# Rounding the next segment's tokens in four steps of the scan instead of one

**Profile.** How to read it: one execution, slowest core, us unless ns; L and a number is a source line. 1 busy time by engine, 2 the same in 40 slices (tenths; PEclk the granted TensorE clock), 3 DMA queues, 4 the chain that set the end, 5 groups by cost and what they waited for, 6 DMA issues and landing times. The chain is left out here.

```text
span 3081.2 us, 120443 instructions
## 1 busy us (share of the span) xinstructions
PE 2654.4 (86%) x48945; PEld 1485.8 (48%) x48945; DVE 2534.7 (82%) x7599; ACT 2066.1 (67%) x4309; POOL 1766.1 (57%) x1988
## 2 busy tenths in 40 slices
PE   5887999999999999872340899999999999999998
PEld 2342333333333333372230566666666666666666
DVE  5688999999998999576706789988988888888987
ACT  5786999999999999720000666766666666676665
POOL 5883222222222222241063788888888888888887
PEclk9997999999999999985655999999999999999999
DMA  4675434444434443093023000000000000000000
GB/s 133 202 245 156 93 88 92 95 108 93 91 92 95 106 94 89 23 311 89 0 44 90 10 11 6 9 11 11 11 11 11 11 11 11 4 11 11 11 8 11
DMA packets 173600, 200.99 MB, mean 65 GB/s; under 512 B 31152, under 2 KB 134512, under 8 KB 172784
## 3 DMA queue, kind: packets, MB, share of 16 engines
q1 hardware_dynamic: 170480, 191.87, 24.0%
q0 software_dynamic: 2560, 1.35, 0.4%
HBM read 125.10 MB, written 67.24 MB: 62 GB/s over the span
## 5 line engine op out<-in xcount | busy, mean ns | idle before, releaser
L851 ACT ACTIVATE at_pA<-at_ps 128x512 f32<-128x512 f32 x1024 | 551.9, 615 | 55.5 <-DVE at_ps L903 48.9
L912 DVE CUSTOM_DVE_ANT_0 at_junk<-at_ps,w_cmask 128x512 f32<-128x512 f32 (+3 forms) x1024 | 463.1, 485 | 100.5 <-PE at_ps L754 92.9
L903 DVE TENSOR_TENSOR at_ps<-at_ps,w_ratio 128x128 f32<-128x128 f32 (+3 forms) x1024 | 450.9, 491 | 2.0 <-PE at_ps L748 0.5
L720 POOL TENSOR_SCALAR_AFFINE_SELECT at_pB<-at_pB 128x128 f32<-128x128 f32 x256 | 74.8, 292 | 637.4 <-ACT at_pB L857 635.1
L857 ACT ACTIVATE at_pB<-at_ps 128x512 f32<-128x512 f32 (+1 forms) x768 | 379.7, 532 | 52.9 <-PE at_ps L761 47.0
L2004 POOL TENSOR_TENSOR sc_rb<-sc_rb,v_sin 128x512 f32<-128x512 f32 x256 | 326.7, 1276 | 53.5 <-DVE sc_ra L2262 53.5
L2040 PE MATMUL sc_ps<-sc_xT,v_wqkv 128*128 128x512 f32 x512 | 293.8, 657 | 3.0 <-PEq L56 1.4
L748 PE MATMUL at_ps<-at_aq,at_ak 72*128 72x512 bf16 x1024 | 277.7, 387 | 0.5 <-DVE at_mx L912 0.2
L761 PE MATMUL at_ps<-at_bq,at_bk 75*128 75x512 bf16 (+3 forms) x1024 | 265.8, 302 | 1.5 <-ACT at_pB L857 0.9
L781 PE MATMUL at_ps<-at_pA,at_v 128*32 128x512 f32 x2048 | 261.3, 605 | 1.2 <-ACT at_oT L840 1.2
L1999 POOL TENSOR_TENSOR sc_sk<-sc_ee,sc_relu 128x512 f32<-128x512 f32 x128 | 167.9, 1312 | 143.5 <-ACT sc_ee L2200 143.5
(11 more groups left out here) (319 smaller groups left out, 6088.8 us busy)
## 6 DMA issues: line engine op xcount, KB each, us to landing
parts_scratch<-fr_parts SPq DMA_DIRECT2D x64, 384.0 KB, 4.1
at_bk<-parts_scratch SPq DMA_DIRECT2D x192, 96.0 KB
at_ak<-parts_scratch SPq DMA_DIRECT2D x192, 96.0 KB
v_scratch<-fr_v SPq DMA_DIRECT2D x32, 352.0 KB, 4.5
at_v<-v_scratch SPq DMA_DIRECT2D x32, 352.0 KB, 3.5
at_bq<-parts_scratch SPq DMA_DIRECT2D x128, 64.0 KB
at_aq<-parts_scratch SPq DMA_DIRECT2D x128, 64.0 KB
on_scratch<-at_on SPq DMA_DIRECT2D x32, 256.0 KB, 2.2
```

The source lines that it names most:

```text
L851: act.activation(pA[:, n % A_RING, j * S:(j + 1) * S], src, ACT.Exp).then_inc(exped, 1)
L903: dve.tensor_tensor(src[:, 0:wide], src[:, 0:wide], W["ratio"][:, S - wide:S], ALU.mult).then_inc(tilted, 1)
L912: ins = dve.tensor_tensor_reduce(junk[:, P * j * (j + 1) // 2:P * (j + 1) * (j + 2) // 2], src[:, col:col + wide], W["cmask"][:, S - wide: ...
```

**Timings so far.**

| | before |
|---|---|
| time, median of 3 runs | 3086.09 us (3084.91 to 3090.39) |
| profiled execution, its own time | 3082.91 us |
| its span | 3081.2 us |
| PE (TensorE) busy | 2654.4 us, 86% |
| DVE (VectorE) busy | 2534.7 us, 82% |
| ACT (ScalarE) busy | 2066.1 us, 67% |
| POOL (GpSimd) busy | 1766.1 us, 57% |
| mean granted TensorE clock | 0.932 of full speed |

**Task.**

```python
def fake_quant_fp8(t):
    amax = jnp.max(jnp.abs(t))
    scale = 448.0 / jnp.maximum(amax, 1e-12)
    q = (t * scale).astype(jnp.float8_e4m3fn).astype(jnp.float32)
    return q / scale

def step(carry, inp):                       # one segment of 32 tokens, 16 heads of 64
    mem, z = carry
    q_s, k_s, v_s, qn_s, kn_s = inp         # q, k rotated; v; q, k not rotated
    scores = jnp.where(mask, einsum('bhnd,bhmd->bhnm', q_s, k_s) * SCALE, -jnp.inf)
    sdpa = einsum('bhnm,bhmd->bhnd', softmax(scores), v_s)
    sq = elu(qn_s) + 1
    num = einsum('bhnk,bhkv->bhnv', sq, mem)
    den = einsum('bhnk,bhk->bhn', sq, z)[..., None]
    out = beta * num / (den + 1e-6) + (1 - beta) * sdpa        # q's recall and its division
    sk = elu(kn_s) + 1
    prev_v = einsum('bhnk,bhkv->bhnv', sk, mem) / einsum('bhnk,bhk->bhn', sk, z)[..., None]
    mem = mem + einsum('bhnk,bhnv->bhkv', sk, v_s - prev_v)
    z = z + sk.sum(axis=2)
    return (mem, z), out

xn = layernorm(x)
x = x + scan_of(step, xn * ln_g + ln_b) @ w_out \
      + einsum('bsd,od->bso', fake_quant_fp8(xn), fake_quant_fp8(weight)) + bias
```

**Patch.** The four rounding instructions of a segment, until now one after the other in step 5 of eight, are issued one each in steps 4, 5, 6 and 7, at the same place of the step (after the scores' subtraction, in front of the division of q's recall). The turning of the rounded tokens and its copy out of PSUM move from step 6 to step 7. The preparation of the first segment, ahead of the loop, keeps the old form.

```diff
--- before.py
+++ after.py
@@ -1874,6 +1874,19 @@
             wait_h(pool, j)
             pool.tensor_tensor(hb[:, j % 2], ht[:, j % 2], V["bias"][:].unsqueeze(1).broadcast_to([P, BG, D]), ALU.add).then_inc(G["hb_d"], 1)
 
+        def round_piece(dve, link, n, k):
+            v, m = flat(tq[:]), flat(mq[:])
+            if k == 0:
+                wait(dve, "tq_d", n)
+                link(dve.tensor_scalar(m.bitcast(I32), v.bitcast(I32), 0x7F800000, None, ALU.bitwise_and))
+            elif k == 1:
+                link(dve.tensor_scalar(m, m, Q_LEAST, Q_ROUND, ALU.max, ALU.mult))
+            elif k == 2:
+                link(dve.tensor_tensor(v, v, m, ALU.add))
+            else:
+                wait(dve, "xqt", n - 1)
+                dve.tensor_tensor(flat(xq[:]), v, m, ALU.subtract).then_inc(G["xq_d"], 1)
+
         def round_fp8(dve, link, n):
             wait(dve, "tq_d", n)
             wait(dve, "xqt", n - 1)
@@ -1936,6 +1949,7 @@
 
         PT = PER * PAIRS
         STEPS = PT + 6
+        ROUND, TURN_Q = 4, 7
         inside = lambda p: 0 <= p < PT
         starts = range(0, PT, PAIRS)
 
@@ -1960,7 +1974,7 @@
                     user(("k", s), "rp", 2 * s + 2)
                 for j in at_step(s, 5):
                     user(("x", j), "xt_c", j)
-                for j in at_step(s, 6):
+                for j in at_step(s, TURN_Q):
                     user(("xq", j), "xqt_c", j)
                 if s - 13 in starts:
                     user(("y", (s - 13) // PAIRS), "ydone", (s - 13) // PAIRS + 1)
@@ -2309,8 +2323,9 @@
                             moments(dve, link, j)
                         for j in at_step(s, 2):
                             shifts(dve, j)
-                        for j in at_step(s, 5):
-                            round_fp8(dve, link, j)
+                        for k in range(4):
+                            for j in at_step(s, ROUND + k):
+                                round_piece(dve, link, j, k)
                         p = s - 2
                         if inside(p):
                             wait(dve, "qr_s", p + 1)
```

**After the run.** New time over old: 0.9848, so faster.

| | before | after |
|---|---|---|
| time, median of 4 runs each | 3088.24 us (3084.91 to 3094.23) | 3043.35 us (3037.45 to 3046.19) |
| ratio to before | 1 | 0.9848, 95% interval 0.9833 to 0.9862 |
| profiled execution: its own time, its span | 3082.91 us, 3081.2 us | 3040.86 us, 3039.0 us |
| VectorE busy | 2534.7 us | 2537.3 us |
| TensorE busy | 2654.4 us | 2637.5 us |

The kernel is 44.9 us faster, 3.0 us for each of the 15 segments, where 28 us were forecast. VectorE is as busy as before; TensorE is 17 us less busy with the same matmuls, and that is the first hint.

The account below looks back on a forecast made before the run. Bound: the scan's steps, in which VectorE and TensorE release each other. Per segment 3.3 - 0.5 - 0.5 - 0.4 = 1.9 us, 15 times 28 us, gave 3058 us, range 3045 to 3072; faster 0.92.

Parts of the forecast that it names:

- VectorE idles for about 1 us in front of the division: Ordinary scan step: VectorE waits 0.98 us for TensorE's recall of q; about 1.0 us of the 4.27 us rounding lies there.
- the relief is 3.3 us a segment: Rounding step: the 3.3 us of rounding outside the wait delay division and TensorE's update, once in each of 15 segments.
- the single instructions overhang their waits by 0.5 + 0.5 + 0 + 0.4 = 1.4 us: Rounding instructions in waits of their own: first overhangs 0.5 us, second 0.5 by a stall, third fits, fourth 0.4.
- moving the turn costs some tenths of a us: Rounded tokens turned a step later: next projection of q waits for the bank ScalarE empties, some tenths of a us.
- The slower end, 3098 us: Three stalls delay fully (1.5 us), projection waits 0.8 us more, TensorE's queue returns only 1.5 us; slower, chance 0.03.
- the scan starts at about 1,850 us: Kernel timeline: from about 1,850 us on the kernel is the scan.

**Why the prediction was right in direction and too small.**

The main cause of the gain, 44.9 us (ratio 0.9848, interval 0.9833 to 0.9862), is that four rounding instructions, 4.27 us by their medians, no longer stand between TensorE's recall and the division of q's recall in one step. A kernel with no rounding in the scan took 3029.58 us, against 3088.75 us of the kernel before on that chip. So the rounding cost 59 us, 2.4 us of them ahead of the loop, and in the loop's profile 3.94 us for each segment. Of these 0.86 us are TensorE's lowered clock behind the wait, and the rest is the wait itself. One instruction per step leaves 0.84 us a segment.

Point by point:

- **That VectorE idles for about 1 us in front of the division, and that the rest of the rounding delays the step.** Right. In a segment compared before and after, the rounding step went from 14.91 to 11.29 us; the division starts 2.80 us sooner in it (8.73 against 5.93 us from the step's start, both steps read from the start of the first shuffle of q).
- **That the relief is 3.3 us a segment.** This step failed: it was 3.94 us. The sum held only the delay of the division, and that it had right: without any rounding the division starts 5.48 us after the step's start, with all four instructions 8.74 us (medians). It left out what TensorE does after it has waited about 3 us. In 13 of the 15 rounding steps its granted clock had fallen to 0.50; in the segment compared, behind a wait of 2.95 us, the update, the turning of x and the turning of y took 1.30 + 1.11 + 1.00 us instead of 0.91 + 0.66 + 0.60 us, 1.24 us more. About 0.8 us of that reaches the end of the step (6.18 against 5.36 us from the division to the next step). This is shown by a run and not only read. With the rounding left where it was, and two unused matmuls put into TensorE's wait, the kernel took 3074.12 us, 14.6 us less (ratio 0.9952, interval 0.9937 to 0.9967), and the clock stayed at 1.00. By the profile this is 0.86 us a segment, which leaves 3.94 - 0.86 = 3.08 us to the delay itself, a little less than the 3.3 us priced. And in one rounding step of the kernel before the clock stayed at 1.00 behind a wait of 2.97 us: that step took 14.07 us, as with the two matmuls.
- **That the single instructions overhang their waits by 0.5 + 0.5 + 0 + 0.4 = 1.4 us.** This step failed too: 0.84 us was left. The first was priced at the 1.51 us that it took in step 5. In step 4 it took 0.84 us, as a median, since the GpSimd operation that it waits out had begun earlier there, and it fitted nearly whole. The second did catch a stall, as forecast: 1.44 instead of 0.43 us, 0.4 us past its wait, but its step became only about 0.25 us longer than the same step without any rounding (11.29 against 11.04 us). The fourth took 1.71 us, and its step became 0.46 us longer than without rounding (11.11 against 10.65 us), as forecast.
- **That moving the turn costs some tenths of a us.** Right: TensorE's projection of q waits 13 times, 0.4 us each, for the copy. With the move alone the kernel took 3091.42 us, ratio 1.0008 (0.9999 to 1.0018), no difference that the interval separates from none; its profile has 0.29 us a segment more.
- **The slower end, 3098 us.** It took three full stalls and a queue on TensorE that gives back half of the relief. Two full stalls came, not three, and TensorE gave back more than the delay taken away, since its instructions became faster.
- **That the scan starts at about 1,850 us.** Misread: its first shuffle starts at 1697 us. The sum does not hang on it, since it counts segments.

The account: 3.3 - 1.4 = 1.9 us a segment were forecast, and 3.94 - 0.84 = 3.1 us came. Of the missing 1.2 us, 0.64 us is the relief (0.86 us for the clock, less 0.22 us by which the delay gave back less than priced) and 0.56 us the overhangs. Over 15 segments that is 18 us, against the 17 us by which the gain exceeds the forecast.

The profile before the change already showed the clock: the transposes of x had a median of 421 ns and a minimum of 272 ns in it, and 273 ns as their median after the change. By the Trainium skill, "TensorE: Matmul & The Clock Gate", Part 1, half rate is the array's default, and activity is what releases it. By that rule the trace agrees where the clock fell: 0.50 behind 2.95 us of idle time, 1.00 behind 1.28 us. That it stayed at 1.00 behind two waits of 2.97 and 3.17 us shows that the wait's length alone does not decide.

VectorE's stalls are read from the timelines; no run took GpSimd's work away. But the timelines leave little room. The loops of the kernel before, of the changed one and of the one with two instructions in each of two steps hold 180 rounding instructions. The 93 that began while a GpSimd operation ran ended 0.27 to 0.30 us (the first two of the four) or 0.54 to 0.56 us (the last two) after that one's end; the 87 others took 0.42 to 0.43 or 0.68 to 0.69 us. By the Trainium skill, "SBUF — State Buffer", section on who interferes with whom, VectorE and GpSimd share a port pair that one instruction holds until it is done, for VectorE's two-port modes and for two inputs from SBUF. By that rule the trace agrees: the same bf16 subtraction took 1.71 us beside a GpSimd operation and 0.69 us in GpSimd's idle time. But by the records a stalled instruction is not held up for its whole length: it ends 0.28 or 0.55 us behind GpSimd's, where alone it takes 0.42 or 0.69 us.

**What to carry to other kernels.**

Work that has to go ahead of something that another engine waits for is best cut to the size of the wait that is there anyway; what it costs is the part that sticks out, and not its duration. When a delay keeps TensorE idle for some 3 us, look at the matmuls behind the wait: if their median is above their minimum and the granted clock of the stretch is low, the delay costs more than its length, and removing it gives more. And an instruction's duration that holds a stall belongs to its place: the neighbour's phase decides it, so price it at the new place, alone and in company.

**What the runs showed of the hardware that I had not expected.**

- TensorE's granted clock fell to 0.50 after one idle time of 2.95 us in a scan in which it is otherwise busy more than nine tenths of the time, and was back at 1.00 in the next step. It did so in 13 of 15 such steps; in two, behind 2.97 and 3.17 us, it stayed at 1.00. Idle times of up to 1.43 us, in the same step, did not bring it down.
- Adding 30 unused matmuls to a kernel made it 14.6 us faster.
- Four VectorE instructions that took 4.67 us one per step took 3.30 us in pairs, because the second of each pair ran free of GpSimd's operation.
- A stalled rounding instruction on VectorE ended a fixed time after GpSimd's operation: 0.27 to 0.30 us for the tensor_scalar of 128x512, which takes 0.42 us alone, and 0.54 to 0.56 us for the tensor_tensor, which takes 0.69 us alone. Its price in a new place can be read off GpSimd's timeline.
